# Attention with group norm, one core: first h split on two engines, two q tiles behind the first scores, last copies on two engines, earlier projections, second group product between the two v

**Profile.** How to read it: one execution, slowest core, us unless ns; L and a number is a source line. 1 busy time by engine, 2 the same in 40 slices (tenths; PEclk the granted TensorE clock), 3 DMA queues, 4 the chain that set the end, 5 groups by cost and what they waited for, 6 DMA issues and landing times.

```text
span 3355.7 us, 66951 instructions
## 1 busy us (share of the span) xinstructions
PE 3289.6 (98%) x24128; PEld 2483.9 (74%) x24128; DVE 2895.4 (86%) x3601; ACT 2010.0 (60%) x3857; POOL 1656.2 (49%) x2762
## 2 busy tenths in 40 slices
PE   4999999999999999999999999999999999999998
PEld 4777777777777777777777777777777777777775
DVE  6888888888888888888888888888888888888886
ACT  4665665665665656656656666566566566565663
POOL 3454554554545544545545455445455454554452
PEclk9999999999999999999999999999999999999999
DMA  5888888888878888888888787878888788887777
GB/s 124 197 195 196 198 193 196 194 198 192 199 195 196 195 195 197 196 193 197 196 193 198 193 199 190 199 196 196 196 194 198 191 198 195 198 193 189 185 190 179
DMA packets 312633, 646.84 MB, mean 193 GB/s; under 512 B 80624, under 2 KB 146160, under 8 KB 312304
## 3 DMA queue, kind: packets, MB, share of 16 engines
q1 hardware_dynamic: 270784, 573.87, 72.6%
q10 hardware_dynamic: 41520, 68.71, 7.2%
HBM read 71.84 MB, written 33.55 MB: 31 GB/s over the span
## 4 chain that ended last, share of the span: by engine, by line
PE 94%; DVE 2%; SPq 1%; ACT 1%; DMA 0%; POOL 0%; issue 0%; ACTq 0%; POOLq 0%
PE pv_ps L372 25%; PE s_ps L343 23%; PE c_ps L408 7%; PE c_ps L409 7%; PE c_ps L410 7%; PE c_ps L422 4%; PE c_ps L424 3%; PE c_ps L423 3%; PE c_ps L390 3%; PE c_ps L391 3%; PE c_ps L392 3%; PE pv_ps L354 3%; DVE turned L624 1%; SPq L314 1%; ACT probs L465 1%; DVE neg_max L641 1%
## 5 line engine op out<-in xcount | busy, mean ns | idle before, releaser
L465 ACT ACTIVATE probs<-s_ps,neg_max 128x1024 f32<-128x1024 f32 x1024 | 1140.9, 1115 | 790.5 <-DVE neg_max L641 787.4
L641 DVE TENSOR_REDUCE neg_max<-s_ps 128x1 f32<-128x1024 f32 x1024 | 1205.1, 1219 | 257.2 <-PE s_ps L343 257.2
L624 DVE STREAM_TRANSPOSE turned<-probs 128x1024 f32<-128x1024 f32 x1024 | 1233.6, 1229 | 88.6 <-ACT probs L465 69.3
L372 PE MATMUL pv_ps<-probs_t,v 128*64 128x256 f32 x8192 | 943.0, 383 | 5.6 <-DMA probs_t<-turned 5.6
L372 PEld LDWEIGHTS pv_ps<-probs_t,v 128*64 128x64 f32 x8192 | 566.8, 137 | 357.3 <-issue 99.3
L408 PE MATMUL c_ps<-h_hi,w_hi 128*128 128x256 f32 x2048 | 592.0, 289 | 12.8 <-POOL h_lo L765 8.0
L485 ACT ACTIVATE staged<-c_ps,qk_bias 64x256 f32<-64x256 f32 x1024 | 480.9, 470 | 179.2 <-PE c_ps L410 165.9
L409 PE MATMUL c_ps<-h_lo,w_hi 128*128 128x256 f32 x2048 | 580.2, 283 | 0.0
L410 PE MATMUL c_ps<-h_hi,w_lo 128*128 128x256 f32 x2048 | 579.5, 283 | 0.0
L814 POOL COPY inv_wide<-inv_sum 128x256 f32<-128x256 f32 x256 | 102.1, 399 | 884.4 <-PE pv_ps L354 874.7
L408 PEld LDWEIGHTS c_ps<-h_hi,w_hi 128*128 128x128 f32 x2048 | 392.8, 192 | 18.4 <-issue 7.5
(11 more groups left out here) (68 smaller groups left out, 4946.9 us busy)
## 6 DMA issues: line engine op xcount, KB each, us to landing
probs_t<-turned SPq DMA_DIRECT2D x4096, 128.0 KB, 2.5
x_res<-in_x ACTq DMA_DIRECT2D x128, 256.0 KB, 3.6
result<-x_res ACTq DMA_DIRECT2D x128, 256.0 KB, 2.9
x_next<-in_x SPq DMA_DIRECT2D x480, 64.0 KB, 2.1
probs_t<-in_L_conv_qkv_w SPq DMA_DIRECT2D x48, 64.0 KB, 6.1
turned<-in_x SPq DMA_DIRECT2D x8, 128.0 KB, 6.1
turned<-in_x ACTq DMA_DIRECT2D x8, 128.0 KB, 6.4
probs_t<-in_L_conv_proj_w SPq DMA_DIRECT2D x4, 256.0 KB, 3.4
```

What stands on the lines that cost most here:

```text
L372: last = nc.tensor.matmul(pv_ps[side][CH * par:CH * (par + 1), 0, :], v_sb[:, ring_of(i, parity), CH * chunk:CH * (chunk + 1)], p_t[:, par ...
L465: nc.scalar.activation(probs[k % 2][:, :], s_ps[k % 2][:, :], ACT.Exp, bias=neg_max[:, k % 4:k % 4 + 1], accum_out=row_sum[:, (k // HALF) ...
L624: nc.vector.transpose(dst, probs[k % 2][:, :].rearrange("p (k b j) -> p k b j", k=CHUNKS, b=QUADS)).then_inc(probs_turned, 1)
L641: nc.vector.tensor_reduce(neg_max[:, k % 4:k % 4 + 1], s_ps[k % 2][:, :], AX.X, ALU.max, negate=True).then_inc(max_ready, 1)
```

**Starting point.**

| | before |
|---|---|
| median of 3 runs | 3357.51 us (3355.78 to 3359.09) |
| profiled execution, its own time | 3357.48 us |
| its span | 3355.7 us |
| TensorE busy | 98% of the span |
| VectorE busy | 86% |
| ScalarE busy | 60% |
| GpSimd busy | 49% |
| DMA rate over the span | 193 GB/s |
| chain that ended last, on TensorE | 94% |

**Computes.**

```python
# x: (16, 32, 32, 512) f32, taken as B=16, T=1024, C=512; 8 heads of 64 channels, 32 groups, eps 1e-6
h = group_norm(x, scale, bias)            # mean and variance of each group of 16 channels over T
qkv = h @ qkv_w + qkv_b                   # 512 -> 1536
q, k, v = split(qkv), q and k each scaled by 64 ** -0.25, reshaped (bs * 8, length, 64) from rows of 512
w = softmax(einsum('btc,bsc->bts', q, k)) # the plain reshape makes a head of 128 tokens x 8 chunks
a = einsum('bts,bsc->btc', w, v)          # so scores are 1024 x 1024 inside a block of 128 tokens
out = x + (a @ proj_w + proj_b)
```

**Change tried.**

- Start: the second half of the first h is rounded and split by VectorE instead of GpSimd, with semaphores of its own. Fourteen small matmuls on the identity follow the second group product of the first batch. The products and the staging of tiles six and seven of the first pair (q tiles 2 and 3) move from before slot 0 into slot 0 of batch 0, behind its scores and exponentials; the scores of the first block already wait tile by tile.
- Every batch: the small matmul of the group variance moves from slot 46 to slot 48, between the two v products. Reading it, the affine constants on GpSimd and the norm of the second half follow later than before (slot 48, slot 48 ahead of the split of h, and slot 50).
- End: of the 16 transfers of the last half block, five become copies on ScalarE and five on VectorE. The projection of the second last block moves to slot 0 of the last round, and the first half of each projection waits only for the first half of its input.

```diff
--- before.py
+++ after.py
...
 GROUP_MEAN_SLOT = 44
-GROUP_VAR_SLOT = 46
+GROUP_VAR_SLOT = 48
+START_VAR_SLOT = 46
...
+LAST_BY_ACT = [(0, 0), (0, 1), (0, 2), (0, 3), (1, 0)]
+LAST_BY_DVE = [(1, 1), (1, 2), (1, 3), (2, 0), (2, 1)]
...
-def group_product(k):
-    return {GROUP_MEAN_SLOT: 0, GROUP_VAR_SLOT: 1}.get(k)
+def group_product(b, k):
+    return {GROUP_MEAN_SLOT: 0, START_VAR_SLOT if before_start(b) else GROUP_VAR_SLOT: 1}.get(k)
...
         h_split = sem("h_split")
+        h_start_rounded = sem("h_start_rounded")
+        h_start_split = sem("h_start_split")
...
         def group_product_taken(b, k):
-            return group_taken, 2 * (b + 1) + group_product(k) + 1
+            return group_taken, 2 * (b + 1) + group_product(b, k) + 1
...
                         to = (a + step) % QUADS
+                        if half == N_HALVES - 1 and (step, a) in LAST_BY_ACT + LAST_BY_DVE:
+                            continue
...
                     pe.wait_ge(probs_ready, s - 1)
-                if group_product(k - 2) is not None and within(b + 1, BATCHES):
+                if group_product(b, k - 2) is not None and within(b + 1, BATCHES):
...
                     pe.wait_ge(w_ready, 3 + KT)
-                pe.wait_ge(attn_ready, 2 * h + 2)
...
                 for j in range(KT):
+                    if j % 2 == 0:
+                        pe.wait_ge(attn_ready, 2 * h + 1 + j // 2)
...
                 for t in range(KT):
+                    if g == 0 and n == 0 and t == 2:
+                        pe.wait_ge(h_start_split, 1)
...
             def average_groups(b, k):
-                n = group_product(k)
+                n = group_product(b, k)
...
+            def keep_running():
+                for n in range(14):
+                    nc.tensor.matmul(c_ps[0][:, 0:P], ident[:, :], ident[:, :], start=True, stop=True)
...
+            def large_products(b, k):
+                for i, (kind, n) in enumerate(LARGE[k % 16]):
+                    if i == (1 if k == GROUP_VAR_SLOT else SMALL_BEFORE):
+                        average_groups(b, k)
+                    make[kind](b, k, i, n)
...
                         spread_inverse(b, k)
-                    for i, (kind, n) in enumerate(LARGE[k % 16]):
-                        if i == SMALL_BEFORE:
-                            average_groups(b, k)
-                        make[kind](b, k, i, n)
+                    if b == 0 and k == 0:
+                        large_products(-1, SPB - HALF)
+                    if b == BATCHES and k == 0:
+                        large_products(b, HALF)
+                    elif (b != BATCHES or k != HALF) and (not before_start(b) or k < SPB - HALF):
+                        large_products(b, k)
...
                     average_groups(b, k)
+                    if before_start(b) and k == START_VAR_SLOT:
+                        keep_running()
...
+            def move_last_half():
+                act.wait_ge(probs_turned, N_SLOTS)
+                act.wait_ge(pv_done, N_HALVES - 2)
+                for step, a in LAST_BY_ACT:
+                    to = (a + step) % QUADS
+                    nc.scalar.copy(probs_t[1][Q * to:Q * (to + 1), a, :],
+                                   turned[1][Q * a:Q * (a + 1), to, :]).then_inc(moved[1][to], 16)
...
                     load_residual(b, 2 * (k // 16) - 1)
-                if k % 16 == 12:
+                if b == 0 and k == 0:
+                    stage_qk(-1, SPB - HALF, 0)
+                    stage_qk(-1, SPB - HALF, 2)
+                if k % 16 == 12 and not (before_start(b) and k == SPB - HALF):
                     stage_qk(b, k, 0)
+                    stage_qk(b, k, 2)
...
                     stage_qk(b, k, 1)
-                if k % 16 == 4 or k % 16 == 12:
...
                     stage_qk(b, k, 3)
+                if b == BATCHES and k == 0:
+                    move_last_half()
...
                     norm_x(b, k, 0)
+                    if k != GROUP_VAR_SLOT or before_start(b):
+                        norm_x(b, k, 1)
+                if k == GROUP_VAR_SLOT + 2 and not before_start(b) and within(made_pair(b, k), N_PAIRS):
                     norm_x(b, k, 1)
-                if before_start(b) and k == GROUP_VAR_SLOT:
+                if before_start(b) and k == START_VAR_SLOT:
...
                     round_qkv_weights(0)
-                if before_start(b) and k == GROUP_VAR_SLOT + 4:
+                if before_start(b) and k == START_VAR_SLOT + 4:
...
+            def split_start_h():
+                part = slice(2, 4)
+                h = xt_sb[:, 0, part, :]
+                dve.wait_ge(xt_normed, 2)
+                nc.vector.tensor_copy(h_hi[:, part, :], h).then_inc(h_start_rounded, 1)
+                dve.wait_ge(h_start_rounded, 1)
+                nc.vector.tensor_tensor(h_lo[:, part, :], h, h_hi[:, part, :].bitcast(F32),
+                                        ALU.subtract).then_inc(h_start_split, 1)
...
                     tile = x_next[:, :]
+                if nb == 1 and u == 0:
+                    dve.wait_ge(h_start_split, 1)
...
+            def move_last_half():
+                dve.wait_ge(probs_turned, N_SLOTS)
+                dve.wait_ge(pv_done, N_HALVES - 2)
+                for step, a in LAST_BY_DVE:
+                    to = (a + step) % QUADS
+                    nc.vector.tensor_copy(probs_t[1][Q * to:Q * (to + 1), a, :],
+                                          turned[1][Q * a:Q * (a + 1), to, :]).then_inc(moved[1][to], 16)
...
                     scale_attn(b, k)
+                if b == BATCHES and k == 0:
+                    move_last_half()
...
                     take_v(b, k, 0)
+                if k == GROUP_VAR_SLOT and not before_start(b):
+                    take_variance(b + 1)
...
                 statistics(b, k)
-                if before_start(b) and k == GROUP_VAR_SLOT:
+                if before_start(b) and k == START_VAR_SLOT:
...
                     split_qkv_weights(1)
+                    split_start_h()
                     split_qkv_weights(0)
-                if before_start(b) and k == GROUP_VAR_SLOT + 4:
+                if before_start(b) and k == START_VAR_SLOT + 4:
...
+            def take_variance(nb):
+                if within(nb, BATCHES):
+                    dve.wait_ge(group_full, 2 * nb + 2)
+                    nc.vector.scalar_tensor_tensor(gvar[:, :], small_ps[:, 0:KT], EPS, gmv[:, :, 1],
+                                                   ALU.add, ALU.add).then_inc(group_taken, 1)
...
                     nc.vector.tensor_tensor(dsq[:, :], dmean[:, :], dmean[:, :], ALU.mult).then_inc(aggregated, 1)
-                if k == GROUP_VAR_SLOT:
-                    dve.wait_ge(group_full, 2 * nb + 2)
-                    nc.vector.scalar_tensor_tensor(gvar[:, :], small_ps[:, 0:KT], EPS, gmv[:, :, 1],
-                                                   ALU.add, ALU.add).then_inc(group_taken, 1)
+                if before_start(b) and k == START_VAR_SLOT:
+                    take_variance(nb)
...
             def split_h(b, k):
...
                 at_least(pool, v_full, 2 * g)
-                for n in range(2):
+                halves = 1 if g == 0 else 2
+                for n in range(halves):
...
                     at_least(pool, xt_normed, 2 * g + n + 1)
-                    nc.gpsimd.tensor_copy(h_hi[:, part, :], h).then_inc(h_rounded, 1)
+                    nc.gpsimd.tensor_copy(h_hi[:, part, :], h).then_inc(h_rounded, 2 // halves)
...
                     nc.gpsimd.tensor_tensor(h_lo[:, part, :], h, h_hi[:, part, :].bitcast(F32),
-                                            ALU.subtract).then_inc(h_split, 1)
+                                            ALU.subtract).then_inc(h_split, 2 // halves)
...
                 split_attn(b, (k - EVAC_LAG) // HALF)
+                if k == GROUP_VAR_SLOT and within(b + 1, BATCHES) and not before_start(b):
+                    affine(b)
...
                 widen_inverse(b, k)
-                if k == GROUP_MEAN_SLOT and within(b + 1, BATCHES):
+                if k == GROUP_MEAN_SLOT and before_start(b):
```

**Estimate beforehand.** Between fill and drain TensorE was taken to set the time, busy 98% of the span. Savings of 11 us (boundaries), 6 us (start) and 5.5 us (end) sum to 22.5 us, giving 3335 us, range 3325 to 3346 us.

**Outcome.** Change in run time: -0.47%.

| | before | after |
|---|---|---|
| median | 3357.51 us (3355.78 to 3359.09) | 3342.08 us (3340.41 to 3342.60) |
| span of the profiled execution | 3355.7 us | 3340.3 us |
| TensorE busy | 3289.6 us | 3292.0 us |

The kernel is faster: ratio 0.9953, 95% interval 0.9940 to 0.9967, 15.4 us by the medians. The forecast was 3335 us, 22.5 us less; the range (3325 to 3346) holds the measured time.

The account below looks back on a forecast made before the run.

Parts of the forecast that it names:

- Boundary, forecast 11 us: At each batch boundary, moving the small variance matmul between the two v products saves about 0.75 us x 15 = 11 us.
- The price of the small matmul: Between the two v products, the small variance matmul was to cost perhaps 0.1 to 0.2 us.
- No new wait behind it: Norm and split finish later, but the next q/k products come about 10 us after the v products: no new wait.
- The strongest way to the other side: Affine constants late in slots 48 to 50: TensorE waits some 1.6 us for split h in 15 batches, about 3359 us.
- End, forecast 5.5 us: At the end, ten fewer transfers allow about 4 us, half the projection run earlier about 1.5 us: about 5.5 us saved.
- the single residual buffer would bind: At the end, the single residual buffer's last load may bind after the other savings; no separate size given.
- Start, forecast 6 us: At the start, first scores come some 8 us sooner, but the next exponentials gain less: about 6 us saved.
- ScalarE would limit what follows: At the start, ScalarE must still stage the moved q tiles behind two exponentials, leaving about 6 of some 8 us.

**Why the total was inside the range, and why the start failed.**

The main cause of the measured 15.4 us is the batch boundary. Before, TensorE made a small matmul for the group variance between an attention product and the next scores, and the scores had to wait 0.56 us, 15 times, until VectorE had read the result (8.4 us of waits in the list of waits). With the matmul between the two v products that wait is gone, and each of the 15 boundaries is 0.69 us shorter, 10.3 us in all. With that part alone the kernel took 3347.97 us, 11.6 us less than the kernel before beside it. The rest is the end, 4.9 us in the trace; with the end part alone the kernel took 3351.97 us, 7.6 us less than before. The start gave nothing that can be told: with it alone the kernel took 3356.73 us, ratio 0.9994 with an interval of 0.9985 to 1.0003, where 6 us would be 0.9982.

The total lay inside the range because the range reached 11 us above the forecast. Of the 7.1 us by which the forecast missed, 5.8 us are the start.

Eight traces were taken, of the kernel before, of the changed one, of each part alone and of three variants of the changed one. They show how firm each size is:

| stretch | without the part | with the part |
|---|---|---|
| boundaries: slot 16 to slot 1016 | 3204.35 to 3204.38 us (3 traces) | 3194.03 to 3194.04 us (5) |
| end: slot 1016 to the end | 47.7, 49.0 and 50.5 us (3) | 42.0, 43.2, 43.3, 43.3 and 44.1 us (5) |
| start: scores of slot 16 | at 102.3, 103.2 and 103.5 us (3) | at 102.1 and 102.9 us (2) |

The boundary is worth 10.3 us whatever else is changed. The end is worth 5.9 us by the means, and the start 0.5 us, less than its own scatter.

Point by point:

- Boundary, forecast 11 us from 0.9 us between the attention product and the scores less 0.1 to 0.2 us for the small matmul: measured 10.3 us. The mechanism was right and the term slightly too large. The price of the small matmul was a guess; between the v products it costs about 0.25 us (from slot 46 to slot 48 of the first batch 0.94 us are gained, from 48 to 50 0.26 are lost).
- No new wait behind it: right. The split of the second half of h ended at 628.99 us and the q/k product that needs it started near 631.
- The strongest way to the other side, affine constants that come too late: did not happen. No wait of TensorE for the split h is in the list after the start.
- End, forecast 5.5 us: measured 4.9 us in the traces of the kernel before and the changed one, 5.9 us by the means of the eight. The 4.9 is partly chance. 1.5 us of it come ahead of the last scores, where half clock lay in the one trace and not in the other. Behind them the changed kernel took 29.0 us, where the other four with the end part took 26.4 to 26.7: TensorE waited 3.80 us for the input of the second last projection (2.11 us with the end part alone), and half clock lay under that projection and the attention product behind it, which took 4.70 us against 3.67. The transfers are no longer waited for, and half of the last projection does run while the other half's input is made: TensorE waits 0.61 us there, before 2.19 us. The prediction feared that the single residual buffer would bind, and it does: VectorE's last addition waits for GpSimd's addition of the bias to it (1.3 us), which waits for the load; the last matmul of the projection ended about 0.3 us sooner.
- Start, forecast 6 us: measured 0.2 us in the two traces. This is the step that failed. Its first half was right: the first scores, forecast some 8 us sooner, started 8.6 us sooner. The prediction then said that ScalarE would limit what follows, since it still has to stage the two moved q tiles behind two exponentials. It left TensorE's own order out: between the scores of slots 0 and 2 it now has the two moved products as well as the two v products, where before it had only v. The stretch grew from 7.3 us (52.06 to 59.34) to 14.9 us (43.44 to 58.32). At full clock the two moved products take 1.7 us each, 3.4 us in all. Both moved products use the same PSUM bank, so the second waited 2.0 us until ScalarE had emptied the first in four copies. And in that execution the two score products and the first moved product ran at half clock: 2.9 us against 1.6 for the scores, 2.9 us against 1.7 for the product, 2.5 us together. These three add up to 7.9 us; the stretch grew by 7.6. The products are only moved, and their 3.4 us alone would have left 5.2 of the 8.6 us. The wait for the bank and the half clock brought it down to 1.0 us at slot 2, and the stretch to slot 10, again with more half clock than before, to 0.2 us.

That the move of the q tiles, as it was made, is the part at fault is shown: with only the two tiles put back ahead of the first scores the kernel took 3337.87 us, against 3342.08 us with them moved. Slot 10 came at 82.11 us there, and at 85.11, 85.57 and 85.90 us in three traces with the move, whose half clock lay at different times. The gain of the start was there to be had from the split on two engines, which let the first q/k product go through almost without a stop, and from the small matmuls ahead of it. Together they were worth 3.2 us at slot 10 (85.31 to 82.11); no run had them one by one without the move. The move, which looks best at the first scores, spent it.

Why the move costs is less firmly shown. With the move kept but the second moved tile in the other bank the kernel took 3338.56 us, and slot 10 came at 81.44 us, so moving the tiles need not cost. But in that trace the clock was also full where the changed kernel had half, and the 3.5 us are bank and clock together. Nor is ScalarE out of it, as the prediction had named it: in that trace TensorE still waited 1.97 us for ScalarE's staging, which stood behind the two exponentials. In the changed kernel the wait had another reason: the staging began only when the first moved product, at half clock, was done (49.24 us), and both exponentials were over by 48.9 us.

The parts alone (11.6, 7.6 and 2.8 us by medians) sum to 21.9 us, more than the 15.4 us measured together. Each interval reaches 3 to 4.5 us to either side, and the medians of before differed by 2 us between the runs, so this is not a finding. Nor is the sum 0.2 + 10.3 + 4.9 = 15.4 us a check: it cuts one pair of traces into three stretches. By the means of the eight traces the parts sum to 0.5 + 10.3 + 5.9 = 16.7 us.

What stays open is how much of the 14.9 us between slots 0 and 2 full clock would give back. It would take 2.5 us off the products, but the second product would then wait for ScalarE's exponentials, and the estimate from the execution with the clock full is 1.2 us. No run had the one without the other.

A side matter: the split on VectorE is not free for GpSimd. The subtraction for a k tile on GpSimd took 1.06 us while VectorE made low halves of weights from two tensors in SBUF, and 0.74 us when VectorE had done; ScalarE's staging of the first q tile waited 1.33 us for it. The Trainium skill, page "SBUF — State Buffer", section "Who interferes with whom", says that a VectorE instruction with two SBUF inputs contends with a GpSimd instruction that reads SBUF; this trace agrees.

```profile
36.08 1.06 POOL L862 TENSOR_TENSOR kl<-staged,kh 128x256 fp32r<-128x256 f32 x1
...
39.51 0.74 POOL L862 TENSOR_TENSOR kl<-staged,kh 128x256 fp32r<-128x256 f32 x1
```

```profile
31.90 6.59 DVE L628 SCALAR_TENSOR_TENSOR w_lo<-probs_t,w_hi 128x512 fp32r<-128x512 f32 x8
```

```profile
39.18 3.85 ACT L511 ACTIVATE staged<-c_ps,qk_bias 64x256 f32<-64x256 f32 x8 [1.33 <-POOL kl L862]
```

**What to carry to other kernels.**

A small product whose result another engine must read belongs between two large products that don't need its bank: here that was worth 0.69 us each time, the same in all five traces that had it, and it could be forecast from two rows. When work is moved behind the first use of something, look not at when the first use starts but at what its engine, in order, now has ahead of the second use, and in which banks: an 8.6 us earlier start was worth 0.2 us here. Where a change has several parts, one run with one of them put back shows which of them costs: here, with two tiles put back, the kernel was 4 us faster.

**What the runs showed of the hardware.**

The granted clock at the start is not set by the program alone. The changed kernel, the start part alone and the changed kernel with the swapped bank have the same program up to the first scores, and TensorE waits 3.23 us before them in all three. The clock of 43 to 50 us was 0.54, so mostly at the lower level of 1.2 GHz, in the first, 0.76 in the second and 1.00 in the third; the scores of the first two slots took 2.93 us in the first and 1.6 in the third. With the boundary part alone, whose start is that of before, the stretches of half clock began at 50.3, 64.0 and 77.6 us, where before they began at 48.7 and 76.0 us, and it reached slot 10 1.1 us later (86.44 against 85.31). So about 1 us at the start of a single trace says nothing of the change. At the end the scatter is larger: three traces with the same end took 47.7, 49.0 and 50.5 us from slot 1016 on.

After a rest of 6.4 us (the changed kernel without the fourteen small matmuls) TensorE's first matmuls of 256 columns started 0.21 us apart; behind the fourteen, which filled all but 1.07 us of the same rest, they started 0.12 us apart. The clock column gives 1.00 for all that time, but ahead of some point it is no reading. The trace's record of the clock begins at 36.4 us in the kernel without the small matmuls and at 38.4 us in the kernel before, and that is where the starts go from 0.21 to 0.12 us apart in each:

```profile
36.11 0.41 PE L421 MATMUL c_ps<-h_hi,w_lo 128*128 128x256 f32 x1
36.33 0.31 PE L419 MATMUL c_ps<-h_hi,w_hi 128*128 128x256 f32 x1
36.48 0.28 PE L420 MATMUL c_ps<-h_lo,w_hi 128*128 128x256 f32 x1
36.60 0.28 PE L421 MATMUL c_ps<-h_hi,w_lo 128*128 128x256 f32 x1
```

Ahead of the first entry the pace of the matmuls is the only sign of a slow TensorE.
